# Four edits around a soft mixture of slots: where rows are normalised, by whom, and in what pieces

### What is the reference?

```python
x = x + causal_attention(layernorm(x))
x = x + routed_experts(layernorm(x))        # 2 of 8
x = x + cosine_attention(layernorm(x))      # 16 heads of 64
x = x + slots(layernorm(x))

def slots(x):                               # 64 experts x 32 slots
    logits = (einsum('tzd,ed->tze', x, phi_w) + phi_b).reshape(t, z, 64, 32)
    D, C = softmax(logits, axis=3), softmax(logits, axis=2)
    S = clip(einsum('tznp,tzd->npd', D, x), -33000, 65000)
    S = tanh((S - mean(S)) * rsqrt(var(S) + 1e-5))      # over d
    Y = einsum('npd,ndH->npH', S, expert_w) + expert_b[:, None, :]
    return einsum('tznp,npH->tzH', C, Y)
```

### What does the change do?

In the cosine attention, one step after a batch's final sum has been added to its rows, VectorE takes the statistics of these rows and GpSimd their reciprocal deviation; both are kept in memory of the routing tables whose entries have been used up. The slot layer no longer takes statistics: VectorE normalises twelve batches and ScalarE four, by batches instead of groups of four batches. The subtraction of phi's first row and the split of phi move from GpSimd to VectorE, and the bias row is loaded straight to its place. The slots' chain runs by quarters or halves, its normalisation is folded into the tanh's scale and bias, VectorE instead of ScalarE evicts the transposes, and each quarter is stored to DRAM as it is done. In the second pass TensorE waits for the loads from DRAM ahead of the first mix instead of ahead of the first logits.

```diff
+class FinalRows:
+    def __init__(self, routed):
+        self.mv = routed.gates[:, :].rearrange("p (i two) -> p i two", two=2)
+        self.rstd = routed.places[:, :].bitcast(F32).rearrange("p (b k) -> p b k", b=BATCHES)[:, :, 0:TILES]
...
+                def take_final_rstd(b):
+                    pool.wait_ge(final_mv_ready, b + 1)
+                    nc.gpsimd.tensor_tensor(ln.var[:, :], ln.mv[:, :, 1], ln.eps[:, :], ALU.add).then_inc(final_var_ready, 1)
+                    nc.gpsimd.tensor_copy(final.mv[:, bass.ds(TILES * b, TILES), :], ln.mv[:, :, :])
+                    pool.wait_ge(final_var_ready, b + 1)
+                    nc.gpsimd.tensor_tensor(final.rstd[:, bass.ds(b, 1), :].rearrange("p o t -> p (o t)"), ln.var[:, :], ln.power[:, :],
+                                            ALU.pow)\
+                        .then_inc(final_rstd_ready, 1)
                 def step(after, b, bb, old, par):
                     for s in range(STEPS):
+                        if old is not None and s == FINAL_STEP + 1:
+                            take_final_rstd(old)
...
+                        if s == FINAL_STEP and old is not None:
+                            take_final_statistics(old)
                         if after is not None and ADD_STEP <= s < ADD_STEP + TOP_K:
                             add_expert(after, s - ADD_STEP)
                         if after is not None and s == STATISTICS_STEP:
+                            if old is not None:
+                                dve.wait_ge(final_rstd_ready, old + 1)
+                                nc.vector.tensor_copy(ln.carrier[:, :], gates_now[:, 0:1])
                             ln.take_statistics(nc, dve, rows_of(after), after)
...
+                def take_final_statistics(b):
+                    if isinstance(b, int):
+                        dve.wait_ge(final_rstd_ready, b)
+                    dve.wait_ge(y_added, b + 1)
+                    nc.vector.tensor_copy(ln.carrier[:, :], gates_now[:, 0:1])
+                    for t in range(TILES):
+                        last = nc.vector.bn_stats(ln.stats[:, t, :], rows_of(b)(t))
+                    last.then_inc(final_stats_ready, 1)
+                    dve.wait_ge(final_stats_ready, b + 1)
+                    nc.vector.tensor_copy(ln.carrier[:, :], ln.stats[:, 0, 0:1])
+                    for t in range(TILES):
+                        last = nc.vector.bn_aggr(ln.mv[:, t, :], ln.stats[:, t, :])
+                    last.then_inc(final_mv_ready, 1)
...
-            loads = [(phiT_in[:, :], w["phiT"]), (phi_first[:, :], w["phiT"][0].partition_broadcast(P))]
+            loads = [(phiT_in[1:P, :], w["phiT"][1:P, :]), (phiT_in[0:1, :], w["phi_b"]),
+                     (phi_first[1:P, :], w["phiT"][0].partition_broadcast(P - 1))]
             with nc.Block() as block:
...
-                    sp.wait_ge(phi_taken, 1)
-                    sp.dma_start(phiT_in[0:1, :], w["phi_b"]).then_inc(bias_loaded, 16)
...
+                    for bank in range(BANKS):
+                        tiles = slice(bank * BANK_TILES, (bank + 1) * BANK_TILES)
+                        sp.wait_ge(slot_out_ready, bank + 1)
+                        sp.dma_start(slots_dram.rearrange("j s k d -> (j s) k d")[:, tiles, :], slot_out[:, tiles, :])\
+                            .then_inc(slots_stored, 16)
...
-                    ln.set_up(nc, pool)
-                    ln.take_rstd(nc, pool, 0)
...
-                    pool.wait_ge(slot_mv, 1)
-                    nc.gpsimd.tensor_tensor(var[:, :], mv[:, :, 1], power[:, 1, :], ALU.add).then_inc(slot_var, 1)
-                    pool.wait_ge(slot_var, 1)
-                    nc.gpsimd.tensor_tensor(rstd[:, :], var[:, :], power[:, 0, :], ALU.pow).then_inc(slot_rstd, 1)
+                    for half in range(2):
+                        tiles = slice(half * SLOT_TILES // 2, (half + 1) * SLOT_TILES // 2)
+                        pool.wait_ge(slot_mv, half + 1)
+                        nc.gpsimd.tensor_tensor(var[:, tiles], mv[:, tiles, 1], power[:, 1, tiles], ALU.add).then_inc(slot_var, 1)
+                        pool.wait_ge(slot_var, half + 1)
+                        nc.gpsimd.tensor_tensor(rstd[:, tiles], var[:, tiles], power[:, 0, tiles], ALU.pow).then_inc(slot_rstd, 1)
...
-                    for g in range(LN_GROUPS):
-                        first = ln.tiles * g
-                        ln.run(nc, dve, lambda t: X[:, first + t, :], xn_all[:, first:first + ln.tiles, :], g)
+                    nc.vector.tensor_copy(row_rstd[:, :].rearrange("p (b t) -> p b t", t=TILES), final.rstd).then_inc(row_rstd_ready, 1)
+                    dve.wait_ge(row_rstd_ready, 1)
+                    nc.vector.scalar_tensor_tensor(less_mean[:, :], final.mv[:, :, 0], -1.0, row_rstd[:, :], ALU.mult, ALU.mult)\
+                        .then_inc(less_mean_ready, 1)
+                    def normalise(b):
+                        for i in range(TILES * b, TILES * (b + 1)):
+                            last = nc.vector.tensor_scalar(xn_all[:, i, :], X[:, i, :], final.mv[:, i, 0:1], row_rstd[:, i:i + 1],
+                                                           ALU.subtract, ALU.mult)
+                        last.then_inc(normed_dve, 1)
+                    own = [b for b in range(BATCHES) if b not in ACT_BATCHES]
+                    for b in own[0:5]:
+                        normalise(b)
+                    dve.wait_ge(w_loaded, 16 * len(loads))
+                    dve.wait_ge(first_zeroed, 1)
+                    nc.vector.tensor_tensor(phiT_in[:, :], phiT_in[:, :], phi_first[:, :], ALU.subtract).then_inc(phi_taken, 1)
+                    for b in own[5:7]:
+                        normalise(b)
+                    dve.wait_ge(phiT_high_ready, 1)
+                    nc.vector.tensor_tensor(phiT[1][:, :], phiT_in[:, :], phiT[0][:, :], ALU.subtract).then_inc(phiT_ready, 1)
+                    for b in own[7:]:
+                        normalise(b)
                     dve.wait_ge(phiT_ready, 1)
...
-                    nc.vector.tensor_scalar(slots[:, :, :], ps_slots[:, :, :], SLOT_LOW, SLOT_HIGH, ALU.max, ALU.min).then_inc(clipped, 1)
-                    dve.wait_ge(clipped, 1)
...
                     for bank in range(BANKS):
                         tiles = slice(bank * BANK_TILES, (bank + 1) * BANK_TILES)
+                        nc.vector.tensor_scalar(slots[:, tiles, :], ps_slots[:, tiles, :], SLOT_LOW, SLOT_HIGH, ALU.max, ALU.min)\
+                            .then_inc(clipped, 1)
+                    for half in range(2):
+                        tiles = range(half * SLOT_TILES // 2, (half + 1) * SLOT_TILES // 2)
+                        dve.wait_ge(clipped, 2 * (half + 1))
+                        for s in tiles:
+                            last = nc.vector.bn_stats(stats[:, s, :], slots[:, s, :])
+                        last.then_inc(slot_stats, 1)
+                        dve.wait_ge(slot_stats, half + 1)
+                        for s in tiles:
+                            last = nc.vector.bn_aggr(mv[:, s, :], stats[:, s, :])
+                        last.then_inc(slot_mv, 1)
+                    for half in range(2):
+                        tiles = slice(half * SLOT_TILES // 2, (half + 1) * SLOT_TILES // 2)
+                        dve.wait_ge(slot_rstd, half + 1)
+                        nc.vector.scalar_tensor_tensor(slot_shift[:, tiles], mv[:, tiles, 0], -1.0, rstd[:, tiles], ALU.mult, ALU.mult)\
+                            .then_inc(slot_less_mean, 1)
+                    dve.wait_ge(experts_loaded, 16 * (TILE_EXPERTS + 1))
+                    def turn_to_sbuf(bank):
+                        cols = slice(bank * BANK, (bank + 1) * BANK)
+                        dve.wait_ge(slotsT_made, bank + 1)
+                        nc.vector.tensor_copy(slotsT[:, cols], ps_logits[:, cols]).then_inc(slotsT_ready, 1)
+                    def add_bias(bank):
+                        tiles = slice(bank * BANK_TILES, (bank + 1) * BANK_TILES)
                         dve.wait_ge(experts_made, bank + 1)
-                        last = nc.vector.tensor_tensor(slot_out[:, tiles, :], ps_slots[:, tiles, :], expert_b[:, tiles, :], ALU.add)
-                    last.then_inc(slot_out_ready, 1)
+                        nc.vector.tensor_tensor(slot_out[:, tiles, :], ps_slots[:, tiles, :], expert_b[:, tiles, :], ALU.add)\
+                            .then_inc(slot_out_ready, 1)
+                    for bank in range(BANKS):
+                        turn_to_sbuf(bank)
+                        if bank > 0:
+                            add_bias(bank - 1)
+                    add_bias(BANKS - 1)
...
                     act.wait_ge(set_up, 6)
+                    act.wait_ge(less_mean_ready, 1)
                     for b in range(BATCHES):
+                        if b % TILES == 0:
+                            own = ACT_BATCHES[b // TILES]
```

(109 more changed lines are left out.)

### Where does the old version spend its time?

How to read it: one execution, slowest core, us unless ns; L and a number is a source line. 1 busy time by engine, 2 the same in 40 slices (tenths; PEclk the granted TensorE clock), 3 DMA queues, 4 the chain that set the end, 5 groups by cost and what they waited for, 6 DMA issues and landing times. The chain is left out here.

```text
span 4539.2 us, 70998 instructions
## 1 busy us (share of the span) xinstructions
PE 3988.8 (88%) x24296; PEld 2402.1 (53%) x24408; DVE 3214.7 (71%) x4707; ACT 2260.9 (50%) x3512; POOL 1823.0 (40%) x1341
## 2 busy tenths in 40 slices
PE   4888888868995899999999999999977888789999
PEld 1544444546894333333333333333326777679998
DVE  4666666553223677777777777777768999879998
ACT  1545445566662555555555555555542222245554
POOL 1000000036304655555555555555314555434444
PEclk9999999989996899999999999999988999989999
DMA  3222222232321000000000000000010000000000
GB/s 73 30 34 33 31 30 30 44 136 82 103 77 52 5 5 6 6 6 6 5 5 5 5 5 5 5 5 4 1 51 15 0 0 0 1 24 8 8 8 8
DMA packets 87457, 108.77 MB, mean 24 GB/s; under 512 B 14529, under 2 KB 59585, under 8 KB 86593
## 3 DMA queue, kind: packets, MB, share of 16 engines
q1 hardware_dynamic: 78994, 88.34, 8.4%
q0 software_dynamic: 8192, 16.79, 1.3%
HBM read 41.13 MB, written 37.75 MB: 17 GB/s over the span
## 5 line engine op out<-in xcount | busy, mean ns | idle before, releaser
L1718 ACT ACTIVATE c_probs<-c_ps_scores,c_shift,c_key_scale 128x512 f32<-128x512 f32 x1024 | 740.6, 774 | 661.4 <-PE c_ps_scores L1774 661.4
L449 DVE TENSOR_REDUCE a_neg_max<-a_ps_max 128x1 f32<-128x384 f32 (+3 forms) x704 | 428.5, 638 | 265.2 <-PE a_ps_max L580 261.2
L1551 POOL TENSOR_TENSOR c_square<-c_raw 128x512 f32<-128x512 f32 x256 | 287.7, 1124 | 801.7 <-ACT c_raw L1731 801.5
L1774 PE MATMUL c_ps_scores<-c_queries,c_keys 64*128 64x512 f32 x2048 | 580.6, 644 | 15.1 <-issue 15.1
L1788 PE MATMUL c_ps_out<-c_probs,c_v 128*64 128x512 f32 x2048 | 554.7, 620 | 1.2 <-DVE c_outT L1681 1.1
L1558 POOL TENSOR_TENSOR c_inverse<-c_norm,c_power 128x8 f32<-128x8 f32 x256 | 554.4, 2166 | 0.6 <-DVE c_norm L1641 0.6
L1675 DVE RECIPROCAL c_rsum<-c_ps_sum 128x512 f32<-128x512 f32 x128 | 429.8, 3358 | 139.0 <-PE c_ps_sum L1798 137.7
L1774 PEld LDWEIGHTS c_ps_scores<-c_queries,c_keys 64*128 64x128 f32 x2048 | 154.3, 185 | 373.5 <-ACT c_probs L1718 206.3
L511 ACT ACTIVATE a_probs<-a_ps_st 128x768 f32<-128x768 f32 x256 | 207.5, 811 | 284.8 <-PE a_ps_st L593 284.8
L2066 POOL TENSOR_TENSOR d_expd<-d_expd,d_total 128x1024 f32<-128x1024 f32 x128 | 244.7, 1912 | 233.9 <-DVE d_total L2107 233.9
L578 PE MATMUL a_ps_max<-a_heads_k,a_heads_q 128*128 128x128 bf16 (+3 forms) x992 | 270.0, 310 | 69.9 <-DVE a_neg_max L449 37.1
(11 more groups left out here) (277 smaller groups left out, 8509.5 us busy)
## 6 DMA issues: line engine op xcount, KB each, us to landing
a_heads_q<-a_parts_q SPq DMA_DIRECT2D x192, 64.0 KB
a_heads_k<-a_parts_k SPq DMA_DIRECT2D x192, 64.0 KB
b_sorted_rows<-b_nothing SPq DMA_DIRECT2D x46, 256.0 KB, 3.1
b_w_in<-b_sorted_rows SPq DMA_DIRECT2D x46, 256.0 KB, 2.8
routed_given<-b_w_in SPq DMA_DIRECT2D x46, 256.0 KB, 2.0
out_dram<-x_rows SPq DMA_DIRECT2D x64, 64.0 KB, 1.5
b_w_in<-in_w_W SPq DMA_DIRECT2D x1, 2048.0 KB, 10.0
b_w<-in_w_W SPq DMA_DIRECT2D x8, 256.0 KB
```

The source lines that it names most:

```text
L449: nc.vector.tensor_reduce(neg_max[:, qt, h:h + k], ps_max[:, u % 2, 0:k * cols].rearrange("p (h c) -> p h c", c=cols), AX.X, ALU.max, nega ...
L1551: nc.gpsimd.tensor_tensor(square[i % 2][:, :], raw[i % RAWS][:, :], raw[i % RAWS][:, :], ALU.mult).then_inc(square_ready, 1)
L1718: nc.scalar.activation(probs[pair % 2][:, kt, odd, :], ps_scores[:, 2 * half + odd, :], ACT.Exp, bias=shift[:, h:h + 1], scale=key_scale[p ...
L1774: last = mm(ps_scores[:, 2 * half + odd, :], keys[par][own, pair, kt * P:(kt + 1) * P], queries[par][own, pair, :], start=True, stop=True)
```

### What were the times without the change?

| | before |
|---|---|
| time, median of 3 (us) | 4541.85 (4541.81 to 4542.22) |
| profiled execution: its time / its span (us) | 4541.16 / 4539.2 |
| TensorE busy over the span | 88% |
| VectorE, ScalarE, GpSimd busy | 71%, 50%, 40% |

### What was expected?

The prediction took chains of waits, not any engine, to be the limit where the change acts. Entry 37, slots' chain 11 and DRAM wait 10.5, less 5.5 for the statistics, gave 53 us less: 4489 us, range 4480 to 4504.

### Faster or slower?

New time over old: 1.0044, so close to no change.

The changed kernel takes 4562.09 us (median of 5 runs, 4558.16 to 4565.29), the kernel before 4541.92 us beside it: a ratio of 1.0044, 95% interval 1.0031 to 1.0057. It is slower by 20 us, where 53 us less had been forecast. The profiled execution has a span of 4561.3 us; TensorE is busy for 87% of it.

What follows compares the result with a forecast made beforehand.

Steps and rivals of the forecast that it cites:

- the sum of the entry: Slot layer's entry: ScalarE's about 20 us and VectorE's about 17.5 us, shared, plus head and tail: 25 us, 37 us less.
- the 5 us for head and tail: Slot layer's entry: some 5 us allowed beside ScalarE's and VectorE's work, within the 25 us.
- The chain by quarters: Slots, clip to last expert product: quarters, with ScalarE's tanh beside transposes and products, take 16 us instead of 27: 11 us less.
- The wait for DRAM: Before the second pass: loads vanish behind the first logits; of TensorE's 13.41 us some 3 stay: 10.5 us less.
- The statistics in the attention: Attention: 1.7 us of VectorE and 1.6 us of GpSimd per batch, charged 2 us in all, 3.5 us after the last.
- the rival that the forecast named: Attention: statistics, power and held-up squares delay every batch by 4.3 us, 65 to 69 us, about 4555 us; slower: chance 0.02.
- two waits of VectorE: Attention: VectorE waits 1.43 us for TensorE in that step and about 2 us for GpSimd just before.

### Why was the prediction wrong?

**The main cause.** Phi and the copies of its first row are loaded in 127 rows instead of 128, so that the bias row can go straight to row 0. Both loads, of 1016 KB each, then share a single one of the 16 DMA engines: in the trace the busy share is 0.06, at 27 GB/s, and VectorE's subtraction of phi waits 76.74 us for them. With the loads put back to 128 rows, and the bias row loaded after them, the changed kernel took 4487.24 us instead of 4562.09, 74.9 us less; with each load cut into 112 and 15 rows, all else equal, it took 4492.1 (one run); and the kernel before with the 127-row loads alone took 4606.61 (one run) instead of 4541.69. The Trainium skill's page "DMA: Bandwidth & Descriptors" states the rule in "Why a DMA increments its semaphore by 16 and not by 1": a load is spread over the largest number of engines up to 16 that divides the slowest dimension of both sides, and it names 127 partitions as a case with one engine. The traces agree: the share is 0.06 with 127 rows, and 0.89 with 112 and 15. Its "Specifications" give about 27 GiB/s per engine. That is 29 GB/s; the windows show 27 GB/s, and this is the number used here.

**The step that failed** is the sum of the entry, "With some 5 us of head and tail the entry takes 25 us". The entry is the stretch from the slot layer's first load to its first logits. The sum added up ScalarE's and VectorE's work and has no term for the loads at all. Before the change both loads landed within 7.0 us of their issue, hidden behind the first round of statistics; leaving them out amounts to taking that landing over to loads whose shape the diff had changed. The entry took 99.96 us, 74.7 us more than with loads of 128 rows.

**The rest of the entry's sum held.** With 128-row loads the entry measured 25.2 us, against 25 forecast. That it came this close is in part luck. A ScalarE normalisation takes 0.41 us (1.65 for four), not the 0.29 us that was taken from plain copies, and VectorE waited 3.7 us for GpSimd to zero a row; the 5 us for head and tail happened to cover both.

**The chain by quarters**, from the clip of the slots to the last expert product, was put at 16 us instead of 27. It took 18.4 us instead of 26.9, so it gave 8.5 us and not 11. The first quarter's tanh is done 8.8 us after the clip begins, and from there TensorE transposes and multiplies for 9.6 us almost without a gap. Its transposes and products had taken 8.66 us before the change too, so 16 us would have left 7.3 us for everything ahead of them.

**The wait for DRAM** was forecast to give 10.5 us; it gave 10.35, TensorE's stand going from 13.41 to 3.06 us.

**The statistics in the attention** were charged 2 us in the batches and 3.5 us after the last one. After the last one they cost 4.2 us. In the batches no cost beyond 0.7 us shows. From the first copy of the gates in the attention to its last addition to the rows, the kernel before takes 1971.8 us, the changed one 1972.5, and the changed one with loads of 112 and 15 rows 1971.6. (About half of the 1.3 us by which the last addition comes later lies ahead of the attention, where the change does nothing.) So the rival that the forecast named, a delay of 4.3 us in each batch, did not happen. The forecast named two waits of VectorE that would hide the work: 1.43 us for TensorE "in that very step", and about 2 us for GpSimd just before. The first stands one step ahead of the statistics, a misreading, and the waits of its kind stayed. What shrank are the waits for GpSimd's squares. The waits from 2200 to 2900 us, in each pair first before and then after the change (total, times, longest, in us):

```profile
DVE c_rsum L1675 <- PE c_ps_sum L1798: 43.6, 43, 2.1
DVE c_rsum L1704 <- PE c_ps_sum L1841: 43.2, 46, 1.8
...
DVE c_norm L1638 <- POOL c_square L1551: 45.9, 29, 4.4
DVE c_norm L1667 <- POOL c_square L1575: 41.1, 23, 5.2
```

**The second pass** was forecast to stay as it was. It is 3.2 us shorter in the changed kernel, and 3.5 us with loads of 128 rows. In the latter TensorE's share of its time rises (199.27 us busy of 200 in the middle of the pass instead of 198.09), which may come from a different phase between TensorE and VectorE; no run isolates it.

The forecast of 4489 us is thus close to the time of the change with its loads mended (4487.24). Part of that is two errors that cancel: the chain gave 2.5 us less than forecast, and the second pass 3.5 us that were not forecast at all. And it says nothing for the prediction as made: it left out the one resource, the DMA queue, that then set the entry's length.

### What carries over to other kernels?

A load that a diff reshapes is a new load: price it anew, even if bytes and place in the queue seem the same, and look at the DMA share of its stretch, where 0.06 means one engine of sixteen. Saving one row or one semaphore is not worth a row count that does not spread over the DMA engines: load all 128 rows and overwrite one, or cut the load into pieces that spread (112 and 15 rows took 5 us more than 128 here, in one run). No run here tried other row counts. A change of several good parts can still lose by a detail that serves none of them; putting that detail back alone shows it in one run.

### What did the runs show of the hardware?

- A large load on one DMA engine also holds up the queue behind it. The issue of an 8 KB load next in line took 17.59 us, and 0.23 us when the loads around it were cut so that they spread; four later issues took 60.60 us against 4.62. So the loads for the experts came late too, though nothing in the entry waited for them.
- VectorE's copy of 128x64 values took 1.81 us while GpSimd zeroed one row of 2048 values (1.79 us), and 0.19 us in the run where that row was zeroed later. In the kernel before, the first 16 normalisations took 8.36 us beside GpSimd's subtraction of 128x2048 (4.50 us), and 4.19 us where the 127-row loads had put that subtraction off. The Trainium skill's "SBUF — State Buffer", in "Who interferes with whom", says that VectorE's copies and its operations of a tensor with scalars can enter a mode that also takes a port pair shared with GpSimd, and that whichever of the two engines issues first holds the pair for its whole instruction while the other waits. These durations agree with it; no run tested it by itself, and none shows the mode.
- The granted clock of the changed kernel, 0.50 of full speed (the 1.2 GHz level) while TensorE idled in the entry, was 1.00 in the first pass and 0.99 in the second (the 2.4 GHz level); the first pass took 507.55 us after the long stand, and 506.96 us before the change.
